# Ranks of an edge tile by signs on ScalarE and matmuls with ones, in place of comparisons and a reduction on VectorE

## The chip, the cores and the metric

The kernel runs on one core of one Trainium2 chip. The metric is device time in microseconds, the median of several executions. One further execution was recorded by the profiler; all rows come from that one.

## The reference

Four layers of a graph network on 3125 nodes with 256 channels and 50,000 edges; each layer has a graph part, an attention part and a feed-forward part. The edges are the same in all layers. The parts that matter here are the graph parts of layers 1, 2 and 3:

```python
# layer 1: sum of the messages of a node's incoming edges
self_term = x @ W
msg = x @ M
agg = jax.ops.segment_sum(msg[edge_src], edge_dst, num_segments=x.shape[0])
return jax.nn.relu(self_term + agg)
...
# layer 2: maximum over the incoming edges, needs equal nodes side by side
agg = jax.ops.segment_max(msg, dst, num_segments=n)
...
# layer 3: plain sums over both ends again
m = jax.ops.segment_sum(xt[src], dst, num_segments=n) * Binv[:, None]
```

## The kernel before

The edges are sorted once, at the beginning, into 25 groups of 125 nodes and padded to 416 tiles of 128 edges. A tile's edges belong to one group, but within a tile they stand in any order. `by_dst` is such a list: `by_dst_records` holds four words for each edge, of which word 0 is the other node and word 1 the node's number inside its group.

`sum_edges` adds gathered rows up by node. It handles the 416 tiles in 104 batches of K = 4, one batch a slot, the code unrolled over NB = 8 slots. In each slot every engine walks through its own list of phases, in the order in which the list names them. A phase with lag n works on the batch of n slots ago. The lists of the pass before:

- GpSimd: `gather`, four indirect DMAs of 128 rows of 1 KB (L453). It waits for the indices (`indexed`) and for a free buffer of eight, that is, until the batch seven or eight back has been used by TensorE.
- ScalarE: `number` (L465) turns word 0 of the batch into integers, which are the gather's indices. From batch 8 on it waits for the gather eight batches back.
- TensorE: `add_up` (L489) multiplies one-hot matrices by the gathered rows, four fp32 products, once the rows have landed. Each fp32 product has two records in the trace.
- VectorE: `choose` (L505) makes the one-hots, `collect` (L515) adds the products of the batch before to the sums.

The pass of layer 1 (`layer1`, L2544) runs `NodeOrder` beside this: for each tile, the edges are put in order of their node, with a permutation matrix. Layer 2's maximum needs this order. Its phases are appended to the lists: VectorE makes diagonal matrices of the keys (lag 0, L1662), TensorE spreads them over the partitions with a product by ones (lag 0, L1641), VectorE compares (L1668), sums up to get each edge's rank (L1671) and builds the permutation (lag 1, L1674), TensorE moves the records (lag 2, L1647), VectorE keeps them (lag 3, L1680). Everything is fp32. A copy behind the pass (L2545) puts the ordered records in place.

`reuse` is the wait for a free buffer. `max_edges` (layer 2, L1739 to L1856) is built in the same way, with ScalarE doing index conversion (L1751), scaled copies (L1758) and two PSUM copies (L1764, L1769), unrolled over four slots. ScalarE's functions in the expert stages are at L1111 and L1119.

Of the kernel before, what the change touches and what calls it, by code (L numbers as in the profile page):

```python
# [24 lines left out]
HALF_N = float(N // 2)  # L25
# [114 lines left out]
class EdgeGroups:  # L140
# [7 lines left out]
    K, B = 8, 2  # L148
# [263 lines left out]
def sum_edges(core, name, table, records, edge_group, sums, words=(None,), counted=False, beside=None):  # L412
# [10 lines left out]
    with ExitStack() as c:  # L423
# [1189 lines left out]
class NodeOrder:  # L1613
# [1 line left out]

    def __init__(self, core, name, records, ordered_records, K, unroll):
        self.core, self.name, self.records, self.ordered_records = core, name, records, ordered_records
        self.K, self.unroll = K, unroll  # L1620

    def allocate(self, c):
        nc, name, K = self.core.nc, self.name, self.K

        def sb(n, shape):
            return c.enter_context(nc.sbuf_tensor(f"{name}_{n}", shape, F32))

        self.own, self.diag = sb("own", [128, ET_MAIN]), sb("diag", [128, 2, K, 128])
        self.rank, self.perm = sb("rank", [128, K]), sb("perm", [128, 2, K, 128])
        self.own_p = c.enter_context(nc.psum_tensor(f"{name}_own_p", [128, 2, 512], F32))  # L1630
        self.moved_p = c.enter_context(nc.psum_tensor(f"{name}_moved_p", [128, 2, 512], F32))
        self.diag_made, self.own_made, self.ordered, self.moved = (
            c.enter_context(nc.semaphore(f"{name}_{n}")) for n in ("diag_made", "own_made", "ordered", "moved"))

    def tensor_phases(self, pe):
        nc, K = self.core.nc, self.K

        def spread_own(q, j):
            pe.wait_ge(self.diag_made, q + 1)
            reuse(pe, self.ordered, q, j, 2, self.unroll)  # L1640
            nc.tensor.matmul(self.own_p[:, j % 2, :], self.core.ones[:], self.diag[:, j % 2, :, :].rearrange("p k e -> p (k e)"),  # L1641
                             start=True, stop=True).then_inc(self.own_made, 1)

        def move(q, j):
            pe.wait_ge(self.ordered, q + 1)
            for k in range(K):
                ins = nc.tensor.matmul(self.moved_p[:, j % 2, 4 * k:4 * k + 4], self.perm[:, j % 2, k, :],  # L1647
                                       self.records[:, bass.ds(q * K + k, 1), :], start=True, stop=True)
            ins.then_inc(self.moved, 1)

        return [(0, spread_own), (2, move)]

    def vector_phases(self, dve):

        nc, K = self.core.nc, self.K
        v, wide_k = nc.vector, [128, K, 128]
        v.tensor_scalar(self.own[:], self.records[:, 0:ET_MAIN, 1], 128.0, self.core.row[:, 0:1], ALU.mult, ALU.add)
        dve.drain()

        def make_diag(q, j):  # L1660
            reuse(dve, self.own_made, q, j, 2, self.unroll)
            v.tensor_tensor(self.diag[:, j % 2, :, :], self.core.ident[:].unsqueeze(1).broadcast_to(wide_k),  # L1662
                            self.own[:, bass.ds(q * K, K)].unsqueeze(2).broadcast_to(wide_k), ALU.mult).then_inc(self.diag_made, 1)

        def order(q, j):
            dve.wait_ge(self.own_made, q + 1)
            lower = self.diag[:, j % 2, :, :]
            v.tensor_tensor(lower, self.own_p[:, j % 2, :].rearrange("p (k e) -> p k e", k=K),  # L1668
                            self.own[:, bass.ds(q * K, K)].unsqueeze(2).broadcast_to(wide_k), ALU.is_lt)
            dve.drain()  # L1670
            v.tensor_reduce(self.rank[:], lower, AX_X, ALU.add)  # L1671
            dve.drain()
            reuse(dve, self.moved, q, j, 2, self.unroll)
            v.tensor_tensor(self.perm[:, j % 2, :, :], self.core.col[:].unsqueeze(1).broadcast_to(wide_k),  # L1674
                            self.rank[:].unsqueeze(2).broadcast_to(wide_k), ALU.is_equal)
            dve.drain().then_inc(self.ordered, 1)

        def keep(q, j):
            dve.wait_ge(self.moved, q + 1)
            v.tensor_copy(self.ordered_records[:, bass.ds(q * K, K), :],  # L1680
                          self.moved_p[:, j % 2, 0:4 * K].rearrange("p (k w) -> p k w", w=4))

        return [(0, make_diag), (3, keep), (1, order)]


def max_edges(core, name, table, records, edge_group, best):
# [849 lines left out]
def layer1(core, w, x_t, by_dst, spare):  # L2536
    nc, x = core.nc, core.x
    table = nc.dram_tensor("l1_rows", (N, D), F32).ap()
    layer_norm(core, "l1_norm", x, None, table, x_t)
    with Scope(core, "l1") as sb:  # L2540
        sums, sums_t = sb("sums", [TP, NT, D]), sb("sums_t", [128, KC, N])
        own, other = sb("own", [128, KC, D]), sb("other", [128, KC, D])
        ordered = spare[:, 0:4 * ET_MAIN].rearrange("p (t w) -> p t w", w=4)
        sum_edges(core, "l1_edges", table, *by_dst, sums, beside=NodeOrder(core, "order_dst", by_dst[0], ordered, 4, 8))  # L2544
        small_rows(core, "l1_ordered", lambda dve, call: nc.vector.tensor_copy(by_dst[0][:, 0:ET_MAIN, :], ordered))  # L2545
# [387 lines left out]
```

## Time and profile before

| what | value |
|---|---|
| median of 3 runs | 9987.42 us (9976.68 to 9989.11) |
| profiled execution, own time | 9973.76 us |
| its span | 9971.9 us |
| TensorE busy | 5799.3 us, 58% |
| VectorE busy | 5360.2 us, 54% |
| GpSimd busy | 4124.6 us, 41% |
| ScalarE busy | 1712.6 us, 17% |
| mean granted TensorE clock | 0.738 |

No engine is busy for most of the span: the stages follow each other and each has its own limit, so shares of the whole span say little. One must go to the stage. Busy time of TensorE includes the drain of each product, which overlaps with the next one.

### The profile page before, as it was taken

What the parts mean: (1) busy time and instruction counts of PE and PEld (TensorE: products, weight loads), DVE (VectorE), ACT (ScalarE), POOL (GpSimd) and SP (SyncE); (2) the same over time, 40 slices, a digit from 0 to 9 for tenths busy, and PEclk for the clock granted to TensorE, in tenths of its full rate; (3) what the DMA queues carried; (4) which work ended last, traced back from release to release, by engine and by line L of the source; (5) the groups of instructions that cost most, each with busy time, mean ns of one, the idle gap of its engine ahead of it and who ended that gap; (6) DMA issues with size and microseconds to landing.
All of it is one profiled execution on the core that took longest, in us unless ns stands there. A gap on an engine that the chain in (4) does not pass through costs nothing. (4 is left out here: it accounts for less than half of the span.)

```text
span 9971.9 us, 121231 instructions
## 1 busy us (share of the span) xinstructions
PE 5799.3 (58%) x23677; PEld 4077.3 (41%) x23678; DVE 5360.2 (54%) x13970; ACT 1712.6 (17%) x5158; POOL 4124.6 (41%) x4116
## 2 busy tenths in 40 slices
PE   1546577646667756688574335664554545455644
PEld 0111422435445543477463335654333333343333
DVE  7997466543666443677524663333554545455442
ACT  1000255323000121344231000021000000000121
POOL 2641766213544104466002330023776747677013
PEclk6875888868666765899796665577777777677777
DMA  0001133122222112223000000012333333333112
GB/s 9 3 3 32 16 92 89 34 68 69 88 64 64 25 55 68 68 84 84 3 9 17 4 4 0 0 49 78 105 99 102 105 75 105 96 105 104 25 43 89
DMA packets 301100, 556.64 MB, mean 56 GB/s; under 512 B 94290, under 2 KB 189012, under 8 KB 300500
## 3 DMA queue, kind: packets, MB, share of 16 engines
q0 software_dynamic: 182656, 443.72, 16.7%
q1 hardware_dynamic: 118228, 110.72, 3.4%
q14 instruction: 164, 1.34, 0.0%
q8 instruction: 52, 0.85, 0.0%
HBM read 483.59 MB, written 69.14 MB: 55 GB/s over the span
## 5 line engine op out<-in xcount | busy, mean ns | idle before, releaser
L489 PE MATMUL l_edges_psum<-l_edges_rows,l_edges_pick 128*125 128x256 f32 (+1 forms) x4160 | 1532.4, 532 | 1141.9 <-issue 668.6
L489 PEld LDWEIGHTS l_edges_psum<-l_edges_rows,l_edges_pick 128*125 128x125 f32 x4160 | 1043.2, 263 | 1579.0 <-issue 1143.5
L515 DVE TENSOR_TENSOR l_conv_sums<-l_conv_sums,l_edges_psum 125x257 f32 (+1 forms) x1664 | 702.6, 422 | 916.5 <-issue 502.5
L453 POOL DMA_INDIRECT l_edges_rows<-l_rows,l_edges_index x832 | 806.4, 969 | 699.8 <-PE l_edges_psum L489 258.3
L453 POOL DMA_INDIRECT l_edges_rows<-l_table_edges,l_edges_index x832 | 788.5, 948 | 355.8 <-issue 246.1
L197 POOL DMA_INDIRECT src_groups_record_slots<-src_groups_rec_s,src_groups_slot_s x400 | 568.5, 1421 | 330.2 <-DMA src_groups_rec_s<-spare 209.2
L515 DVE TENSOR_TENSOR l_sums<-l_sums,l_edges_psum 125x512 f32 (+1 forms) x832 | 460.4, 553 | 393.1 <-issue 282.1
L1936 POOL DMA_INDIRECT l2f_edges_rows<-l2f_rows,l2f_edges_index x280 | 268.6, 959 | 787.4 <-ACT l2f_edges_index L1948 429.6
L1739 POOL DMA_INDIRECT l_edges_rows<-l_messages,l_edges_index x416 | 418.6, 1006 | 330.8 <-issue 220.6
L489 PE MATMUL l_edges_psum<-l_edges_scaled,l_edges_pick 128*125 128x512 f32 x832 | 439.3, 684 | 192.4 <-DVE l_edges_pick L505 161.2
L1963 PE MATMUL l2f_edges_turned_p<-ident,l2f_edges_score 128*125 128x128 f32 x1120 | 253.7, 422 | 444.2 <-DVEq L1994 412.2
L453 POOL DMA_INDIRECT l_edges_rows<-l_table_nodes,l_edges_index x416 | 394.1, 947 | 245.1 <-issue 122.4
L453 POOL DMA_INDIRECT l_edges_rows<-l_table_mid,l_edges_index x416 | 394.1, 947 | 231.4 <-issue 122.4
L1963 PEld LDWEIGHTS l2f_edges_turned_p<-ident,l2f_edges_score 128*125 128x125 f32 x1120 | 240.7, 328 | 457.0 <-issue 298.6
L472 ACT ACTIVATE l_edges_scaled<-l_edges_rows,by_src_records 128x256 f32<-128x256 f32 x832 | 343.1, 494 | 261.8 <-PE l_edges_psum L489 252.1
L489 PEld LDWEIGHTS l_edges_psum<-l_edges_scaled,l_edges_pick 128*125 128x125 f32 x832 | 172.8, 215 | 458.5 <-issue 237.2
L505 DVE TENSOR_SCALAR l_edges_pick<-col,by_dst_records 128x125 f32<-128x125 f32 x1248 | 282.3, 307 | 124.1 <-issue 116.4
L465 ACT CAST l_edges_index<-by_dst_records 128x4 int32 (+1 forms) x312 | 59.3, 196 | 1678.5 <-DMA l_edges_rows<-l_rows,l_edges_index 696.2
L505 DVE TENSOR_SCALAR l_edges_pick<-col,by_src_records 128x125 f32<-128x125 f32 x1248 | 282.0, 307 | 101.7 <-issue 85.1
L1807 PE MATMUL l_edges_out_p<-l_edges_back_s,l_edges_pick 128*125 128x256 f32 x832 | 275.9, 423 | 74.2 <-DVEq L1857 73.9
L1050 POOL DMA_INDIRECT l2f_experts_rows<-l2f_normed,l2f_source_i x52 | 51.0, 980 | 646.0 <-SPq L1025 624.9
L290 PE MATMUL dst_groups_placed<-dst_groups_above 125*128 125x416 f16 x800 | 212.2, 348 | 182.1 <-DVE dst_groups_above L383 182.1
(869 smaller groups left out, 11922.0 us busy)
## 6 DMA issues: line engine op xcount, KB each, us to landing
l_edges_rows<-l_rows,l_edges_index POOLq DMA_INDIRECT x832, 2.7
l_edges_rows<-l_table_edges,l_edges_index POOLq DMA_INDIRECT x832, 2.8
l0f_e_w<-in_L_ffn_W SPq DMA_DIRECT2D x16, 512.0 KB, 9.8
l_edges_rows<-l_messages,l_edges_index POOLq DMA_INDIRECT x416
l_edges_rows<-l_table_nodes,l_edges_index POOLq DMA_INDIRECT x416, 2.7
l_edges_rows<-l_table_mid,l_edges_index POOLq DMA_INDIRECT x416, 2.8
src_groups_record_slots<-src_groups_rec_s,src_groups_slot_s POOLq DMA_INDIRECT x400, 2.6
l_rows<-l_norm_out_s SPq DMA_DIRECT2D x50, 125.0 KB
```

Source lines behind the costliest of these rows:

```text
L197: self.core.nc.gpsimd.indirect_dma_start(out=self.record_slots, out_offset=bass.IndirectOffsetOnAxis(ap=self.slot_s[:, b, k:k + 1].bitcast ...
L290: ins = nc.tensor.matmul(placed[:, word, 0:et], part_hot[:, j, :], tile_hot[:, j, word, :], start=isinstance(t, int) and t == 0, stop=Fals ...
L453: nc.gpsimd.indirect_dma_start(out=rows[:, j, k, 0:D], out_offset=None, in_=table, in_offset=bass.IndirectOffsetOnAxis(ap=index[:, j, k:k ...
L465: nc.scalar.copy(index[:, j, :], records[:, bass.ds(q * K, K), 0]).then_inc(indexed, 1)
L472: ins = nc.scalar.activation(scaled[:, j % NP, k, i * D:(i + 1) * D], rows[:, j, k, :], ACT.Copy, scale=records[:, bass.ds(q * K + k, 1), ...
L489: ins = nc.tensor.matmul(psum[0:TP, j % NP, k, 0:W], pick[:, j % 4, k, :], source, start=True, stop=True)
L505: ins = v.tensor_scalar(pick[:, j % 4, k, :], core.col[:, 0:TP], records[:, bass.ds(q * K + k, 1), 1], None, ALU.is_equal)
L515: v.tensor_tensor(total, total, psum[0:TP, j % NP, k, 0:W].unsqueeze(1), ALU.add)
L1739: nc.gpsimd.indirect_dma_start(out=rows[:, j, k, :], out_offset=None, in_=table, in_offset=bass.IndirectOffsetOnAxis(ap=index[:, j, k:k + ...
L1807: nc.tensor.matmul(out_p[0:TP, k, :], pick[:, j % 2, k, :], back_s[:, j % 2, k, :], start=True, stop=True)
L1936: nc.gpsimd.indirect_dma_start(out=rows[:, j, k, :], out_offset=None, in_=table, in_offset=bass.IndirectOffsetOnAxis(ap=index[:, j, k:k + ...
L1963: ins = nc.tensor.transpose(turned_p[0:TP, k, a, :], score[:, j % 2, k, a, :], core.ident[:])
```

## The change

`NodeOrder` gets another way to the same order.

- The diagonal of the keys is made on ScalarE, with a scaled Copy of a bf16 identity, four a batch, and holds 128 times the node's number. The position within the tile comes in through a second product of one row. Both products are bf16.
- ScalarE takes the Sign of the difference between each edge's key and the others' keys, from PSUM, four activations a batch.
- The ranks are four matmuls of the signs with a column of ones. The permutation is built on VectorE from them, in fp16.
- The records moved are the two words in use, as fp16 pairs, and VectorE's keeping adds half the number of nodes back to word 0.
- Lags: spreading goes from 0 to 1, the ranks are at 2, moving goes from 2 to 3, the permutation from 1 to 3 and keeping from 3 to 4. ScalarE's new phases have lags 0 and 1 and are appended behind `number`.
- Before the loop VectorE prepares key columns, the fp16 pairs and constants; ScalarE's first Copies wait for that (`ready`).

```diff
-            run_slots(act, Q, NB, [(0, number)] + ([(2, scale)] if weighted else []))
+            run_slots(act, Q, NB, [(0, number)] + ([(2, scale)] if weighted else [])
+                      + ([] if beside is None else beside.scalar_phases(act)))
...
+    def scalar_phases(self, act):
+        nc, K = self.core.nc, self.K
+
+        def make_diag(q, j):
+            if isinstance(q, int) and q == 0:
+                act.wait_ge(self.ready, 1)
+            reuse(act, self.own_made, q, j, 2, self.unroll)
+            for k in range(K):
+                ins = nc.scalar.activation(self.diag[:, j % 2, k, :], self.ident_b[:], ACT.Copy, scale=self.high[:, bass.ds(q * K + k, 1)])
+            ins.then_inc(self.diag_made, 1)
+
+        def compare(q, j):
+            act.wait_ge(self.own_made, q + 1)
+            reuse(act, self.ranks_made, q, j, 2, self.unroll)
+            for k in range(K):
+                ins = nc.scalar.activation(self.sign[:, j % 2, k, :], self.own_p[:, j % 2, k * 128:(k + 1) * 128], ACT.Sign,
+                                           bias=self.less_own[:, bass.ds(q * K + k, 1)])
+            ins.then_inc(self.signs_made, 1)
+
+        return [(0, make_diag), (1, compare)]
...
         def spread_own(q, j):
             pe.wait_ge(self.diag_made, q + 1)
-            reuse(pe, self.ordered, q, j, 2, self.unroll)
-            nc.tensor.matmul(self.own_p[:, j % 2, :], self.core.ones[:], self.diag[:, j % 2, :, :].rearrange("p k e -> p (k e)"),
-                             start=True, stop=True).then_inc(self.own_made, 1)
+            reuse(pe, self.signs_made, q, j, 2, self.unroll)
+            nc.tensor.matmul(self.own_p[:, j % 2, :], self.ones_b[:], self.diag[:, j % 2, :, :].rearrange("p k e -> p (k e)"),
+                             start=True, stop=False)
+            nc.tensor.matmul(self.own_p[:, j % 2, :], self.ones_b[0:1, :], self.own_row[:], start=False, stop=True).then_inc(self.own_made, 1)
+
+        def rank(q, j):
+            pe.wait_ge(self.signs_made, q + 1)
+            reuse(pe, self.kept, q, j, 2, self.unroll)
+            for k in range(K):
+                ins = nc.tensor.matmul(self.moved_p[:, j % 2, 256 + k:257 + k], self.sign[:, j % 2, k, :], self.ones_b[:, 0:1], start=True, stop=True)
+            ins.then_inc(self.ranks_made, 1)
...
-        return [(0, spread_own), (2, move)]
+        return [(1, spread_own), (2, rank), (3, move)]
...
+        v.tensor_scalar(self.high, self.records[:, 0:ET_MAIN, 1], 128.0, None, ALU.mult)
+        v.tensor_scalar(self.less_own, self.records[:, 0:ET_MAIN, 1], -128.0, self.core.row[:, 0:1], ALU.mult, ALU.subtract)
+        v.tensor_scalar(self.pair[:, :, 0], self.records[:, 0:ET_MAIN, 0], -HALF_N, None, ALU.add)
+        v.tensor_copy(self.pair[:, :, 1], self.records[:, 0:ET_MAIN, 1])
...
+        dve.drain().then_inc(self.ready, 1)
 
         def order(q, j):
-            dve.wait_ge(self.own_made, q + 1)
...
-            v.tensor_reduce(self.rank[:], lower, AX_X, ALU.add)
-            dve.drain()
+            dve.wait_ge(self.ranks_made, q + 1)
             reuse(dve, self.moved, q, j, 2, self.unroll)
...
-        return [(0, make_diag), (3, keep), (1, order)]
+        return [(4, keep), (3, order)]
```

## Rows read from the trace of the kernel before

**Rows 1.** Busy time by stages: the ordering pass, then a layer 3 pass without it

```profile
core 0: us, PE busy (x) PEld busy (x) DVE busy (x) ACT busy (x) POOL busy (x), PEclk, DMA share, GB/s
2520.00:3373.00 853.00, 598.81 (x1872) 427.74 (x1872) 557.59 (x1355) 19.76 (x104) 411.57 (x416) 0.70 0.23 65
6945.00:7465.00 520.00, 290.91 (x816) 198.45 (x816) 269.29 (x821) 18.91 (x96) 393.11 (x415) 0.77 0.38 104
```

**Rows 2.** Groups of instructions by line and form, from 2528 to 3373 us

```profile
L453 POOL DMA_INDIRECT l_edges_rows<-l_rows,l_edges_index x411 | 406.8, 990 | 366.1 <-PE l_edges_psum L489 258.3 <-issue 107.8
...
L1674 DVE TENSOR_TENSOR order_dst_perm<-col,order_dst_rank 128x512 f32<-128x512 f32 x104 | 72.3, 695 | 7.8
L1662 DVE TENSOR_TENSOR order_dst_diag<-ident,order_dst_own 128x512 f32<-128x512 f32 x104 | 72.0, 692 | 21.1 <-issue 19.3
L1671 DVE TENSOR_REDUCE order_dst_rank<-order_dst_diag 128x4 f32<-128x512 f32 x104 | 71.3, 686 | 7.7
L1668 DVE TENSOR_TENSOR order_dst_diag<-order_dst_own_p,order_dst_own 128x512 f32<-128x512 f32 x104 | 70.9, 681 | 0.0
...
L465 ACT CAST l_edges_index<-by_dst_records 128x4 int32 x96 | 18.9, 197 | 696.2 <-DMA l_edges_rows<-l_rows,l_edges_index 696.2
```

**Rows 3.** Timeline of the pass's beginning: start, length, engine, [idle before]

```profile
2520.28 0.88 ACT L465 CAST l_edges_index<-by_dst_records 128x4 int32<-128x4 f32 x8 [3.77 <-PEq L535]
2521.33 0.97 POOL L453 DMA_INDIRECT l_edges_rows<-l_rows,l_edges_index  x1 [118.32 <-ACT l_edges_index L465]
...
2525.13 0.95 POOL L453 DMA_INDIRECT l_edges_rows<-l_rows,l_edges_index  x1 [0.30 <-issue]
...
2527.15 0.59 DVE L1657 TENSOR_SCALAR order_dst_own<-by_dst_records,row 128x416 f32<-128x416 f32 x1
...
2528.75 3.78 PE L489 MATMUL l_edges_psum<-l_edges_rows,l_edges_pick 128*125 128x256 f32 x8 [12.79 <-DVE l_edges_pick L505]
...
2532.32 1.91 PE L1641 MATMUL order_dst_own_p<-order_dst_diag,ones 128*128 128x512 f32 x2
```

**Rows 4.** Timeline, the picks of three consecutive batches

```profile
3000.99 1.23 DVE L505 TENSOR_SCALAR l_edges_pick<-col,by_dst_records 128x125 f32<-128x125 f32 x4 [0.28 <-issue]
...
3010.48 1.00 DVE L505 TENSOR_SCALAR l_edges_pick<-col,by_dst_records 128x125 f32<-128x125 f32 x4 [0.28 <-issue]
...
3016.84 0.87 DVE L505 TENSOR_SCALAR l_edges_pick<-col,by_dst_records 128x125 f32<-128x125 f32 x4 [0.28 <-issue]
```

**Rows 5.** The layer 2 pass: timeline, and GpSimd's wait for L1751 over the pass (us, times)

```profile
4302.20 1.01 ACT L1769 COPY l_edges_back_s<-l_edges_back_p 128x1024 f32<-128x1024 f32 x1 [3.98 <-PE l_edges_back_p L1798]
...
4303.11 0.20 ACT L1751 CAST l_edges_index<-by_dst_records 128x4 int32 x1
4303.21 1.28 ACT L1758 ACTIVATE l_edges_steps<-l_edges_step,l_edges_flag 128x128 f32<-128x128 f32 x4
...
4304.19 0.94 POOL L1739 DMA_INDIRECT l_edges_rows<-l_messages,l_edges_index  x1 [1.99 <-ACT l_edges_index L1751]
...
  ACT l_edges_index L1751: 110.2, 78
```

**Rows 6.** Groups of ScalarE instructions, whole kernel

```profile
L1119 ACT ACTIVATE l0f_experts_hidden_s<-l0f_experts_hidden_p,l0f_experts_b_s 128x128 f32<-128x128 f32 x224 | 64.0, 369 | 56.3 <-PE l0f_experts_hidden_p L1087 56.3
...
L1111 ACT ACTIVATE l0f_experts_xt<-l0f_experts_turned_p,l0f_in_shift,l0f_in_gain 128x128 f32<-128x128 f32 x112 | 45.2, 454 | 84.0 <-PE l0f_experts_turned_p L1078 84.0
...
L1119 ACT ACT_TABLE_LOAD x3 | 3.8, 1283 | 0.1
```

**Rows 7.** Timelines of layer 3 passes, gathers and TensorE's groups

```profile
6952.71 0.95 POOL L453 DMA_INDIRECT l_edges_rows<-l_table_nodes,l_edges_index  x1 [0.30 <-issue]
...
6955.60 1.98 PE L489 MATMUL l_edges_psum<-l_edges_rows,l_edges_pick 128*125 128x257 f32 x8 [1.07 <-DMA l_edges_rows<-l_table_nodes,l_edges_index]
...
7538.66 3.59 PE L489 MATMUL l_edges_psum<-l_edges_rows,l_edges_pick 128*125 128x257 f32 x8 [3.35 <-DMA l_edges_rows<-l_table_edges,l_edges_index]
```

**Rows 8.** Group of a bf16 product

```profile
L843 PE MATMUL l1f_route_counts_p<-l1f_route_member,l1f_route_ones_b 125*125 125x400 bf16 x2 | 1.1, 541 | 0.0
```

More of the change, by code:

```diff
@@ L1613, with __init__, sb @@
 class NodeOrder:
-    def __init__(self, core, name, records, ordered_records, K, unroll):
+    def __init__(self, core, name, records, ordered_records, room, K, unroll):
         self.core, self.name, self.records, self.ordered_records = core, name, records, ordered_records
-        self.K, self.unroll = K, unroll
+        self.room, self.K, self.unroll = room, K, unroll
     def allocate(self, c):
         nc, name, K = self.core.nc, self.name, self.K
[L1625 to L1629, printed above, removed]
+        def sb(n, shape, dt=F32):
+            return c.enter_context(nc.sbuf_tensor(f"{name}_{n}", shape, dt))
+        self.high, self.less_own = (self.room[:, i * ET_MAIN:(i + 1) * ET_MAIN] for i in range(2))
+        self.pair = self.room[:, 2 * ET_MAIN:3 * ET_MAIN].bitcast(F16).rearrange("p (t w) -> p t w", w=2)
+        self.ident_b, self.ones_b, self.own_row = sb("ident_b", [128, 128], BF16), sb("ones_b", [128, 128], BF16), sb("own_row", [1, K * 128], BF16)
+        self.twice_col = sb("twice_col", [128, 128])
+        self.shift = sb("shift", [128, K, 2])
+        self.diag, self.sign = sb("diag", [128, 2, K, 128], BF16), sb("sign", [128, 2, K, 128], BF16)
+        self.perm = sb("perm", [128, 2, K, 128], F16)
@@ L1630, in allocate @@
         self.own_p = c.enter_context(nc.psum_tensor(f"{name}_own_p", [128, 2, 512], F32))
         self.moved_p = c.enter_context(nc.psum_tensor(f"{name}_moved_p", [128, 2, 512], F32))
-        self.diag_made, self.own_made, self.ordered, self.moved = (
-            c.enter_context(nc.semaphore(f"{name}_{n}")) for n in ("diag_made", "own_made", "ordered", "moved"))
+        self.ready, self.diag_made, self.own_made, self.signs_made, self.ranks_made, self.ordered, self.moved, self.kept = (
+            c.enter_context(nc.semaphore(f"{name}_{n}"))
+            for n in ("ready", "diag_made", "own_made", "signs_made", "ranks_made", "ordered", "moved", "kept"))
@@ L1646, in move @@
             for k in range(K):
-                ins = nc.tensor.matmul(self.moved_p[:, j % 2, 4 * k:4 * k + 4], self.perm[:, j % 2, k, :],
-                                       self.records[:, bass.ds(q * K + k, 1), :], start=True, stop=True)
+                ins = nc.tensor.matmul(self.moved_p[:, j % 2, 2 * k:2 * k + 2], self.perm[:, j % 2, k, :],
+                                       self.pair[:, bass.ds(q * K + k, 1), :], start=True, stop=True)
             ins.then_inc(self.moved, 1)
-        return [(0, spread_own), (2, move)]
+        return [(1, spread_own), (2, rank), (3, move)]
     def vector_phases(self, dve):
@@ L1656, in vector_phases @@
         v, wide_k = nc.vector, [128, K, 128]
-        v.tensor_scalar(self.own[:], self.records[:, 0:ET_MAIN, 1], 128.0, self.core.row[:, 0:1], ALU.mult, ALU.add)
-        dve.drain()
[L1660 to L1663, printed above, removed]
@@ L1665, in order @@
-        def order(q, j):
-            dve.wait_ge(self.own_made, q + 1)
[L1667 to L1670, printed above, removed]
-            v.tensor_reduce(self.rank[:], lower, AX_X, ALU.add)
-            dve.drain()
+        v.tensor_scalar(self.high, self.records[:, 0:ET_MAIN, 1], 128.0, None, ALU.mult)
@@ new lines, in vector_phases @@
+        v.tensor_scalar(self.less_own, self.records[:, 0:ET_MAIN, 1], -128.0, self.core.row[:, 0:1], ALU.mult, ALU.subtract)
+        v.tensor_scalar(self.pair[:, :, 0], self.records[:, 0:ET_MAIN, 0], -HALF_N, None, ALU.add)
+        v.tensor_copy(self.pair[:, :, 1], self.records[:, 0:ET_MAIN, 1])
+        v.tensor_copy(self.ident_b[:], self.core.ident[:])
+        v.memset(self.ones_b[:], 1.0)
+        v.tensor_copy(self.own_row[:].rearrange("p (k e) -> p k e", k=K), self.core.col[0:1, :].unsqueeze(1).broadcast_to([1, K, 128]))
@@ L1673, in order @@
+        v.tensor_scalar(self.twice_col[:], self.core.col[:], 2.0, -127.0, ALU.mult, ALU.add)
+        v.memset(self.shift[:, :, 0], HALF_N)
+        v.memset(self.shift[:, :, 1], 0.0)
+        dve.drain().then_inc(self.ready, 1)
+        def order(q, j):
+            dve.wait_ge(self.ranks_made, q + 1)
             reuse(dve, self.moved, q, j, 2, self.unroll)
-            v.tensor_tensor(self.perm[:, j % 2, :, :], self.core.col[:].unsqueeze(1).broadcast_to(wide_k),
-                            self.rank[:].unsqueeze(2).broadcast_to(wide_k), ALU.is_equal)
@@ L1676, in order @@
-            dve.drain().then_inc(self.ordered, 1)
+            v.tensor_tensor(self.perm[:, j % 2, :, :], self.twice_col[:].unsqueeze(1).broadcast_to(wide_k),
+                            self.moved_p[:, j % 2, 256:256 + K].unsqueeze(2).broadcast_to(wide_k), ALU.is_equal).then_inc(self.ordered, 1)
         def keep(q, j):
             dve.wait_ge(self.moved, q + 1)
-            v.tensor_copy(self.ordered_records[:, bass.ds(q * K, K), :],
-                          self.moved_p[:, j % 2, 0:4 * K].rearrange("p (k w) -> p k w", w=4))
@@ L1683, in vector_phases @@
-        return [(0, make_diag), (3, keep), (1, order)]
+            v.tensor_tensor(self.ordered_records[:, bass.ds(q * K, K), :],
+                            self.moved_p[:, j % 2, 0:2 * K].rearrange("p (k w) -> p k w", w=2), self.shift[:], ALU.add).then_inc(self.kept, 1)
+        return [(4, keep), (3, order)]
 def max_edges(core, name, table, records, edge_group, best):
@@ L2542, in layer1 @@
         own, other = sb("own", [128, KC, D]), sb("other", [128, KC, D])
-        ordered = spare[:, 0:4 * ET_MAIN].rearrange("p (t w) -> p t w", w=4)
-        sum_edges(core, "l1_edges", table, *by_dst, sums, beside=NodeOrder(core, "order_dst", by_dst[0], ordered, 4, 8))
-        small_rows(core, "l1_ordered", lambda dve, call: nc.vector.tensor_copy(by_dst[0][:, 0:ET_MAIN, :], ordered))
+        ordered = spare[:, 0:2 * ET_MAIN].rearrange("p (t w) -> p t w", w=2)
+        sum_edges(core, "l1_edges", table, *by_dst, sums, beside=NodeOrder(core, "order_dst", by_dst[0], ordered, spare[:, 2 * ET_MAIN:5 * ET_MAIN], 4, 8))
+        small_rows(core, "l1_ordered", lambda dve, call: nc.vector.tensor_copy(by_dst[0][:, 0:ET_MAIN, 0:2], ordered))
         turn_rows(core, "l1_turn", sums, sums_t)
```

## The prediction

> **What bounds the kernel now.** I read the busy time by stages first, because the change touches one stage. The pass over the edges of layer 1 lasts from 2520 to 3373 us, 853 us, and carries the ordering; the layer 3 passes do the same gathering and summing without it, and the first of them, from 6945 to 7465, takes 520 us [rows 1]. Both have the same 104 batches of four tiles, so a batch costs 8.2 us here and 5.0 us there. The reader is to see that 3.2 us a batch, 333 us in all (853 - 520), is the most that any cheaper ordering could give back.
>
> What makes 5.0 us the floor is GpSimd: one gather holds it for 0.95 us, and the fourth of a batch begins 3.80 us after the first (2521.33 to 2525.13) [rows 3], 1.27 us for each; four are 5.1 us, 5.0 where the queue runs full.
>
> The groups of instructions of the stage come next [rows 2]. VectorE spends 692 + 681 + 686 + 695 ns a batch on the four wide operations of the ordering, beside four picks, four additions and a small copy. In the timeline [rows 4] VectorE goes from a pick at 3000.99 through additions, the diagonal, the comparison, the sum and the permutation to the next pick at 3010.48, then 3016.84: 9.5 us and 6.4 us for two batches, 8.0 us on average. GpSimd meanwhile sits idle until TensorE has used up a batch of rows (258 us) [rows 2]: the gathers run up to eight batches ahead and are held back by buffers, so VectorE's order of work sets the pace. ScalarE has 19 us of work in the stage and waits 696 us for gathers [rows 2]; that wait is harmless only because the number it writes is for eight batches later.
>
> **The change, part by part.** *What it takes from VectorE.* The diagonal, the comparison and the sum leave it (692 + 681 + 686 ns, with two drains of some 0.07 us between them: 2.2 us a batch). The permutation stays, 512 elements from PSUM and SBUF: the row of the comparison, which also read PSUM, was 681 ns, so 0.69 us stays. The small copy becomes an addition of half the width (0.17 us stays). Left alone, VectorE's batch would be 8.2 - 2.2 = 6.0 us.
>
> *What it takes from TensorE.* The fp32 product that spreads the keys becomes two bf16 products, and the four fp32 moving products become four 16-bit ones plus four of one column. TensorE gets less work; none of this is where the stage will be decided.
>
> *What it adds to ScalarE.* Four Copy activations of 128 x 128 and four Sign activations of 128 x 128 from PSUM a batch. The nearest rows are the four scaled copies of the layer 2 pass, 1.28 us for four [rows 5], and the 128 x 128 activations from PSUM with a bias, 369 ns each [rows 6]. So 1.28 us for the Copies, and 1.28 to 1.47 us for the Signs; I take 1.35 us. Busy time of ScalarE in the stage would go from 19 us to about 290 us, far under the span. Work is not the trouble, the order is.
>
> *What stands behind the wait.* ScalarE's list for slot s is now: the gather indices of batch s (L465), Copies of batch s, then Signs of batch s-1. The Signs wait for the spread keys of batch s-1. TensorE's list for slot s is: summing of batch s (L489, which waits until all rows of batch s have landed), then the spreading of s-1, because the spreading has moved from lag 0 to lag 1. So Signs of s-1 wait for the summing of s, which waits for the gather of s. And queued behind those Signs on ScalarE are the gather indices of batch s+1, for which GpSimd waits. The gather of s+1 therefore can't be issued before the gather of s has landed and been multiplied. Up to eight batches in flight become one. The trace already shows a small case of it: in the layer 2 pass the index conversion L1751 starts only behind a copy that had waited 3.98 us for a product of TensorE, and GpSimd sits idle 1.99 us for it [rows 5]; that is 110 us over the pass [rows 5]. There it is the depth of four and a shorter loop that keep it small.
>
> The Trainium skill, "PSUM — Partial Sum Buffer", section "Engine vs sequencer instructions", says that ScalarE, VectorE and GpSimd take their queues strictly first in, first out. By it nothing on ScalarE can overtake a waiting Sign, so the serial loop must appear; rows 5 agree.
>
> *The loop, from one index conversion to the next.*
> - conversion to first gather, start to start: 4303.11 to 4304.19 = 1.08 us [rows 5]
> - first to fourth gather issue: 3.80 us [rows 3]
> - fourth issue to TensorE's start on the rows: 6952.71 to 6955.60 = 2.89 us [rows 7]
> - summing until the next product can start: 2528.75 to 2532.32 = 3.57 us with the clock at 1.2 GHz [rows 3]. At 2.4 GHz the group of eight lasts 1.98 us, not 3.78 [rows 7], which gives about 1.8 us
> - two bf16 products of 512 columns: the nearest bf16 row has 400 columns and 541 ns [rows 8]. 112 columns more at 1.2 GHz are 0.09 us, and the second adds 512 / 1.2 GHz = 0.43 us behind the first: 1.1 us (0.55 us at the high clock, half of it)
> - Signs: 1.35 us.
>
> The semaphores' own travel is inside these start-to-start times except behind the spreading, where I take nothing. The sum is 13.8 us with the clock at 1.2 GHz and 11.5 us at 2.4 GHz. TensorE would idle for some 7.5 us of each loop. After idle times of 12.8 us the group took 3.78, after 3.35 us 3.59, after 1.07 us 1.98 [rows 3, 7], so the beginning of each group is at the low level. A rise inside the group is possible, so I take 13.6 us. Other work of a batch lies beside it: VectorE's 6.0 us, the Copies and the one-column and moving products fall into the 7.7 us in which the gather is on its way. If that cover were missing, the Copies would add 1.28 us.
>
> *Ends of the stage.* The first index conversion stays at 2520.3. The Copies of batch 0 now wait for VectorE's preparations: they start at 2527.15, and where one operation of 416 columns took 0.59 us [rows 3] there are now ten short ones, most of them shorter, together about 3.3 us (ten such rows would be 5.9 us); with 1.3 us of Copies the second conversion comes at about 2531.7. Then 102 loops of 13.6 us = 1387 us, then the gather, sum, spread and Signs of the last batches (13.5 us) and one rank, permute, move and keep (about 5 us): 3937. Before, the stage ended at 3373. The difference is +564 us. The copy behind the stage halves in width, and I leave out its gain of under a microsecond.
>
> All later stages use the same records in the same form and move as a block. Sum: the profiled execution is 9973.8 us (span 9971.9), so 10538 us. The median of the three runs is 9987.4, 13.7 us above the profiled execution; on that basis I predict 10550 us, 5.6% slower.
>
> **The rivals.**
> 1. *Table loads on top.* If Copy and Sign did not share a table of ScalarE, each batch would swap twice. A load is 1283 ns [rows 6]. The one ahead of the Copies is covered by the gather, the one ahead of the Signs is in the loop: 103 x 1.28 = 132 us, total 10680 us. Against it: in the expert stages an Identity (L1111, x112) and a Gelu (L1119, x224) take turns with three loads at the line of the Gelu and none at that of the Identity [rows 6]. The Trainium skill, "ScalarE: Activation LUTs", section "Table sets: the hidden batching unit", says that a switch of set costs about 2.7 us and that cheap functions such as copy are in every set; by its price two switches outside any cover would be an estimated 560 us more, by its second sentence none. The trace's load is 1.28 us, and the measurement counts. Chance 4%.
> 2. *The clock stays high.* Every group of products runs at 2.4 GHz: 11.5 us a loop, 102 x 2.1 = 214 us less, 10336 us. Against it the 3.6 to 3.8 us after long idle times. Mixed outcomes between are part of the main case. Chance 5%.
> 3. *The relief of VectorE decides (faster).* The mechanism is the queue depth: if index conversions still ran eight batches ahead of the Signs' wait, the stage would be set by VectorE at 6.0 us a batch, 104 x 2.2 = 229 us less, 9760 us. It decides when ScalarE's loop through the gather is shorter than VectorE's 6.0 us. The loop holds 3.80 us of issues, 2.89 us of landing and 1.8 us of summing even at best, 8.5 us, and so it can't as I read the lists. Chance 4%.
> 4. *A draw.* The loop lands at the old 8.2 us, if gather landing and the summing overlapped in a way that I have not seen: 9987 us. Chance 2%.
>
> **How the numbers follow.** The main case, 10550 us with 13.6 us a loop, has 85%. Its own range is 12.3 to 14.2 us a loop, 10417 to 10611 us. The whole range reaches down towards the high clock and up towards the table loads: 10380 to 10650 us. For this kernel 0.2% (20 us) is about what a measurement can tell from no change. Slower by more: 85 + 4 + 5 = 94%; within: 2%; faster: 4%.
>
> **What would show it.** In the profile after: GpSimd idle about 8.9 us before the first gather of each batch, released by the index conversion L465, instead of 258 us released by L489; ScalarE's Signs idle for the spread keys, and L465's wait for gathers gone; the stage from 2520 to about 3940 us; TensorE's granted clock nearer to 0.5 there than to the 0.70 of before; VectorE's wide operations down from four to one. If GpSimd's gathers keep their pitch of under 1.3 us through several batches, the serial loop is not there and the forecast falls. If the loop is there with other lengths, the term to look at is the summing at the low clock.

## The result

The changed kernel takes 10543.1 us (median of 4 runs, 10535.9 to 10543.8) against 9982.2 us for the kernel before, run beside it (9976.7 to 9989.1). The ratio is 1.056, with a 95% interval of 1.0542 to 1.0578: slower by 561 us. The forecast was 10550 us.

The whole loss is in the ordering pass. The busy time of that stretch, in the columns of [rows 1]:

```profile
2523.00:3944.00 1421.00, 497.09 (x1834) 312.31 (x1872) 356.05 (x1051) 248.65 (x936) 393.34 (x416) 0.61 0.14 38
```

It takes 1421 us where it took 853, and every engine but ScalarE has less to do than before. TensorE, the busiest, is busy for 35% of it. That is the picture of a serial loop: the engines take turns.

The groups of instructions in the stretch 2520 to 3935, to be read against [rows 2]:

```profile
L453 POOL DMA_INDIRECT l_edges_rows<-l_rows,l_edges_index x416 | 393.3, 946 | 1131.1 <-ACT l_edges_index L465 1030.5 <-issue 100.6
...
L1650 ACT ACTIVATE order_dst_diag<-order_dst_ident_b,spare 128x128 bf16<-128x128 bf16 x416 | 134.2, 411 | 9.3 <-DVEq L1703 9.3
L1657 ACT ACTIVATE order_dst_sign<-order_dst_own_p,spare 128x128 bf16<-128x128 f32 x408 | 116.4, 368 | 1147.1 <-PE order_dst_own_p L1671 1021.0 <-PE order_dst_moved_p L1677 126.0
...
L1708 DVE TENSOR_TENSOR order_dst_perm<-order_dst_twice_col,order_dst_moved_p 128x512 f16<-128x512 f32 x101 | 69.5, 688 | 1.1 <-issue 0.3
...
L465 ACT CAST l_edges_index<-by_dst_records 128x4 int32 x88 | 18.6, 212 | 0.0
```

The reader is to see three things. GpSimd, which waited 258 us for row buffers that TensorE had to free [rows 2], now waits 1030 us for the index conversion L465 (118 of them before the pass begins). L465 itself waits for nothing (0.0), where it had waited 696 us for gathers: it stands in ScalarE's queue behind the Signs L1657, and these wait 1021 us for TensorE's spreading. So the wait shows at the Sign, its cause lies in the gather, and the one who pays is again the gather. VectorE keeps one wide operation of four.

One loop of the timeline, all engines that take part, from one index conversion to the next:

```profile
3005.45 0.21 ACT L465 CAST l_edges_index<-by_dst_records 128x4 int32 x1
...
3006.63 0.94 POOL L453 DMA_INDIRECT l_edges_rows<-l_rows,l_edges_index  x1 [8.93 <-ACT l_edges_index L465]
...
3010.38 0.95 POOL L453 DMA_INDIRECT l_edges_rows<-l_rows,l_edges_index  x1 [0.30 <-issue]
...
3013.19 3.75 PE L490 MATMUL l_edges_psum<-l_edges_rows,l_edges_pick 128*125 128x256 f32 x8 [8.62 <-issue]
...
3017.30 0.60 PE L1671 MATMUL order_dst_own_p<-order_dst_own_row,order_dst_ones_b 1*128 1x512 bf16 x1 [0.36 <-issue]
...
3018.05 1.14 ACT L1657 ACTIVATE order_dst_sign<-order_dst_own_p,spare 128x128 bf16<-128x128 f32 x4 [11.22 <-PE order_dst_own_p L1671]
...
3019.06 0.21 ACT L465 CAST l_edges_index<-by_dst_records 128x4 int32 x1
```

3005.45 to 3019.06 is 13.61 us. Over the pass, from the first permutation to the last (2560.7 to 3942.9, 103 steps), it is 13.42 us a batch; before it was 8.08 (2537.1 to 3369.8). In what follows, the us a batch are always taken so. This measure puts the loop itself a little low, since the last three permutations follow one another 1.1 us apart, when no gather is left to wait for. From the second batch's first gather to the last batch's (2534.56 to 3925.60, 102 loops) it is 13.64 us.

### The profile page after: what moved, and what is told of

Same layout as the page of the kernel before. It is cut to its first block and busy times, and to the rows that moved or that the text cites. A ratio compares the mean times of both kernels' runs of the same rounds, so it can differ in the third digit from the quotient of the medians.

```text
span 10541.4 us, 122321 instructions
## 1 busy us (share of the span) xinstructions
PE 5695.7 (54%) x23639; PEld 3967.8 (38%) x23678; DVE 5157.8 (49%) x13667; ACT 1941.9 (18%) x5990; POOL 4105.1 (39%) x4116
## 5 line engine op out<-in xcount | busy, mean ns | idle before, releaser
L490 PE MATMUL l_edges_psum<-l_edges_rows,l_edges_pick 128*125 128x256 f32 (+1 forms) x4160 | 1587.9, 548 | 1968.2 <-issue 1470.1
L490 PEld LDWEIGHTS l_edges_psum<-l_edges_rows,l_edges_pick 128*125 128x125 f32 x4160 | 1078.2, 272 | 2414.4 <-issue 1999.8
L1657 ACT ACTIVATE order_dst_sign<-order_dst_own_p,spare 128x128 bf16<-128x128 f32 x416 | 118.6, 368 | 1160.4 <-PE order_dst_own_p L1671 1034.4
```

Source lines behind the costliest of these rows:

```text
L490: ins = nc.tensor.matmul(psum[0:TP, j % NP, k, 0:W], pick[:, j % 4, k, :], source, start=True, stop=True)
L1657: ins = nc.scalar.activation(self.sign[:, j % 2, k, :], self.own_p[:, j % 2, k * 128:(k + 1) * 128], ACT.Sign, bias=self.less_own[:, bass. ...
```

## The experiments

All were compared with the kernel before, run beside them on the same chip; its medians there were 9976 to 9988 us. The times of e2, e9 and e10 are medians of 4 runs, that of e11 of 10; the other experiments ran once.

| run | us | us a batch |
|---|---|---|
| before | 9982 | 8.08 |
| changed | 10543 | 13.42 |
| e4, kernel before with the bare wait | 10513.7 | 13.17 |
| e7, kernel before with the lag alone | 10064.8 | 8.93 |
| e1, changed, index one batch ahead | 9833.4 | 6.68 |
| e3, changed, spreading at lag 0 | 9844.2 | 6.78 |
| e9, changed, two ahead | 9671.1 | 5.10 |
| e2, changed, four ahead | 9673.3 | 5.08 |
| e8, kernel before, four ahead | 9974.5 | 8.08 |
| e5, changed, TensorE kept busy | 10410.1 | 12.22 |
| e6, changed, Signs twice | 10627.3 | 14.25 |
| e10, e2 with one wide operation more | 9701.7 | 5.40 |
| e11, kernel before, diagonal early | 9951.3 | 7.87 |

**The wait by itself (e4).** The ordering stays as it was, on VectorE in fp32. ScalarE only waits.

```diff
             run_slots(act, Q, NB, [(0, number)] + ([(2, scale)] if weighted else [])
+                      + ([] if beside is None else [(1, lambda q, j: act.wait_ge(beside.own_made, q + 1))]))
...
-        return [(0, spread_own), (2, move)]
+        return [(1, spread_own), (2, move)]
```

> The kernel before with its fp32 ordering wholly on VectorE, and two things alone taken from the change: the spreading product moved from lag 0 to lag 1 on TensorE, and on ScalarE, behind the index conversion, a bare wait for the spread keys of the batch before. ScalarE does no work for it. Serial-loop theory: the loop is that of the changed kernel without the Signs and with an fp32 spreading of about 1.9 us in place of 1.2: about 13.2 us a batch, the execution at 10450 to 10520 us. Rival (the loss is ScalarE's or TensorE's new work, the wait is covered by gathers that run ahead): within 50 us of the kernel before plus what the lag alone costs.

10513.7 us, 13.17 us a batch. The waits of the pass:

```profile
ACT l_edges_index L465 <- PE order_dst_own_p L1642: 1332.3, 102, 17.8
POOL l_edges_rows L453 <- ACT l_edges_index L465: 977.8, 103, 118.2
```

A wait without any work behind it, and the lag, bring 529 us (against 9985.1 beside it) of the 561, although VectorE's relief is missing from this kernel. So the loss doesn't need ScalarE's eight activations.

**The lag by itself (e7).** The same without ScalarE's wait, the second half of the edit above alone.

> The kernel before with only the spreading product moved from lag 0 to lag 1 on TensorE; ScalarE as it was. Serial-loop theory: gathers still run ahead, GpSimd never waits for the index conversion; VectorE's comparison now waits for the summing of the same slot, so a batch is some 9 us in place of 8.2 (pick 1.0, summing 3.6 or 2.0, spreading 1.9, compare to permute 2.3), the execution 9980 to 10080 us. Rival (the lag and not ScalarE's wait makes the loss): 10400 us or more.

10064.8 us, 8.93 us a batch: as the theory had it. GpSimd waits for row buffers as before, and for the index only ahead of its first gather:

```profile
POOL l_edges_rows L453 <- PE l_edges_psum L489: 354.2, 87, 6.9
...
POOL l_edges_rows L453 <- ACT l_edges_index L465: 119.9, 1, 119.9
```

The lag costs 80 us. It puts VectorE's comparison behind the summing of its slot, and VectorE now waits 85 us for the spreading product there, where it had waited for none [rows 2]. The other 450 us of e4 come with ScalarE's wait.

**More gathers under way (e1, e9, e2).** ScalarE's index conversion runs `ahead` batches early, with 1, 2 and 4; the records are padded, so that the last ones read harmless words.

```diff
+            ahead = 1 if beside is not None else 0
+
+            def number_of(n, jn):
+                if not (isinstance(n, int) and n < NB):
+                    act.wait_ge(gathered[jn], (n - jn) * (16 * K // NB))
+                nc.scalar.copy(index[:, jn, :], records[:, bass.ds(n * K, K), 0]).then_inc(indexed, 1)
+
             def number(q, j):
-                if not (isinstance(q, int) and q < NB):
-                    act.wait_ge(gathered[j], (q - j) * (16 * K // NB))
-                nc.scalar.copy(index[:, j, :], records[:, bass.ds(q * K, K), 0]).then_inc(indexed, 1)
+                if ahead and isinstance(q, int) and q == 0:
+                    for n in range(ahead):
+                        number_of(n, n)
+                number_of(q + ahead, (j + ahead) % NB)
```

> The changed kernel, with ScalarE's index conversion running one batch ahead of its place, so that two gathers may be under way. Serial-loop theory: the same loop of 13.6 us now serves two batches, 6.8 us a batch, so 102 x 6.8 = 694 us less than the changed kernel: 9850 us. If TensorE's and VectorE's own order bounds it first, 7 to 7.5 us and 9870 to 9920 us. Rival (the loop's length comes from slow ScalarE work or a slow clock that every batch pays): 10300 us or more.

> The changed kernel, with the index conversion two batches ahead, three gathers under way. Depth theory: the loop of about 13.6 us shared by three is 4.5 us, below GpSimd's 5.0, so the time is that of four ahead, 9673 us, or a little more, up to 9720 us, as a late batch finds less reserve. Rival (the gain grows with each batch of depth): 9750 us.

> The changed kernel, with ScalarE's index conversion four batches ahead, five gathers under way at most. Serial-loop theory: 13.6 / 5 us is below every other limit, VectorE with 6.0 us a batch becomes the bound, and the execution comes to 9760 us, some 220 below the kernel before. Rival (relief of VectorE is worth nothing because TensorE and VectorE wait for each other): 9900 to 9990 us.

One ahead gives 6.68 us a batch, half of 13.4. In most of the pass the first gathers of the batches start 5.0 and 8.6 us apart by turns, together the 13.6 us of the one loop, which now serves two batches. Two and four ahead give 5.10 and 5.08: the loop shared by three is under GpSimd's 5.0 us, and more depth brings nothing. Both beat the kernel before: e2 with a ratio of 0.9687 (0.9671 to 0.9703), e9 with 0.9687 (0.967 to 0.9703), 312 and 317 us less. GpSimd's group in e2 shows that it hardly waits for any other engine:

```profile
L453 POOL DMA_INDIRECT l_edges_rows<-l_rows,l_edges_index x411 | 391.4, 952 | 126.0 <-issue 116.6 <-ACT l_edges_index L467 7.0 <-PE l_edges_psum L498 2.4
```

The depth theory holds at every point. The level does not: 9760 us was expected for VectorE's 6.0 us a batch, and 9673 came. More on this at e10 and e11.

**The same depth by another edit (e3).** The spreading goes back to lag 0, `[(0, spread_own), (2, rank), (3, move)]`.

> The changed kernel, with TensorE's spreading product back at lag 0, all else as changed. The Signs of a batch then wait for the summing of that batch and not of the next, so two gathers can be under way. Serial-loop theory: the same as one batch ahead, 6.8 to 6.9 us a batch, 9830 to 9860 us. Rival (only running the index conversion ahead helps, by taking its wait on old gathers away): 10500 us.

9844.2 us, 6.78 us a batch, as with one ahead. It is the number of gathers under way that counts, not how it comes about. Here too the gathers come 5.0 and 8.6 to 8.7 us apart by turns. With e4 and e7 it says that the loss needs both parts of the edit: the lag without ScalarE's wait costs 80 us, and ScalarE's wait and work without the lag, with VectorE's relief, leave the kernel 140 us faster than before.

**Control (e8).** Four ahead in the kernel before.

> The kernel before, with ScalarE's index conversion four batches ahead. Control: there the conversions are not behind any wait for TensorE, GpSimd waits for free row buffers, so nothing changes: 9985 us within 20. Rival (running ahead is a gain of its own, which would explain part of the 870 us that it gave the changed kernel): 9900 us or less.

9974.5 us against 9984.2 beside it, and the same 8.08 us a batch. The 10 us are no more than the kernel before varies by. Running ahead is no gain of its own.

**The Signs as a term (e6).**

```diff
             for k in range(K):
                 ins = nc.scalar.activation(self.sign[...
+            for k in range(K):
+                ins = nc.scalar.activation(self.extra[:, j % 2, k, :], self.own_p[:, j % 2, k * 128:(k + 1) * 128], ACT.Sign,
+                                           bias=self.less_own[:, bass.ds(q * K + k, 1)])
             ins.then_inc(self.signs_made, 1)
```

> The changed kernel, with the four Signs of each batch done a second time into an unused tile before the signal. Serial-loop theory: four Signs are a term of the loop at 1.14 us (the Signs of the changed kernel's trace), so 102 x 1.14 = 116 us more: 10660 us. Rival (ScalarE's work has cover, only its wait counts): unchanged, 10543 us.

10627.3 us: 84 us more, 0.83 us a batch, not 1.14. The Signs are in the loop. Their price is less than their length, as the timeline of this kernel shows:

```profile
3004.48 1.14 ACT L1657 ACTIVATE order_dst_sign<-order_dst_own_p,spare 128x128 bf16<-128x128 f32 x4 [11.24 <-PE order_dst_own_p L1674]
3005.49 1.16 ACT L1660 ACTIVATE order_dst_extra<-order_dst_own_p,spare 128x128 bf16<-128x128 f32 x4
3006.49 0.24 ACT L465 CAST l_edges_index<-by_dst_records 128x4 int32 x1
```

The conversion comes 2.01 us after the first Sign instead of 1.01, so four Signs are a term of 1.0 us; over the pass's 102 loops this step grew from a mean of 1.01 to 2.02 us. The loop by its gathers grew by 0.84 only (13.64 to 14.48), because the way from the start of the summing to the first Sign became shorter, 4.56 us in the mean where it had been 4.75: in more of the loops TensorE's summing ran shorter than its usual 3.75 us.

**The clock as a term (e5).** TensorE gets six unused fp32 products of 512 columns at the end of each slot.

```diff
+        def idle_products(q, j):
+            reuse(pe, self.signs_made, q, j, 2, self.unroll)
+            for _ in range(6):
+                nc.tensor.matmul(self.own_p[:, j % 2, 0:512], self.core.ident[:], self.core.wide_zeros[:, 0:128].unsqueeze(1).broadcast_to([128, 4, 128]),
+                                 start=True, stop=True)
+
-        return [(1, spread_own), (2, rank), (3, move)]
+        return [(1, spread_own), (2, rank), (3, move), (0, idle_products)]
```

> The changed kernel, with six fp32 products of 512 columns (of zeros, results unused) at the end of each of TensorE's slots, where it waits 8.6 us for the gather. Clock theory (the summing takes 3.75 us in each loop because TensorE idles before it and is granted 1.2 GHz): the six take some 5.1 us at 2.4 GHz, inside the wait, the summing falls to about 2.0 us and the spreading by 0.4 us, the loop from 13.6 to 11.5 us, the execution to 10330 to 10380 us. Rival (3.75 us is what the summing costs after a fresh landing, whatever the clock): no gain, 10540 us or more; six products at 1.2 GHz are 10.2 us and would lengthen the loop to 15 us, 10700 us.

10410.1 us, 12.22 us a batch, 133 us won by giving TensorE useless work. From its timeline, two loops that follow each other:

```profile
3000.31 2.56 PE L490 MATMUL l_edges_psum<-l_edges_rows,l_edges_pick 128*125 128x256 f32 x8 [3.25 <-issue]
...
3004.00 7.56 PE L1690 MATMUL order_dst_own_p<-wide_zeros,ident 128*128 128x512 f32 x12
...
3012.74 1.99 PE L490 MATMUL l_edges_psum<-l_edges_rows,l_edges_pick 128*125 128x256 f32 x8 [1.18 <-DMA l_edges_rows<-l_rows,l_edges_index]
```

After 1.2 us of idle time the eight products take 1.99 us, after 3.3 us 2.56, and without the filling, after 8.6 us, 3.75. Idle time alone does not set it: in the kernel before, 3.35 us of it went with 3.59 us [rows 7]. The clock is a real term of up to 1.8 us in the summing. The gain lies there and nowhere else: from the start of the summing to the first Sign it is 3.48 us in the mean of the loops, where it was 4.75, and the other steps of the loop are as they were. Not all of it came back, because the filling itself fell partly to the low level (7.56 us for six) and left different gaps in different loops.

**Does VectorE or GpSimd bound the good version (e10)?** e2 with the permutation's operation done twice.

```diff
+            v.tensor_tensor(self.extra[:, j % 2, :, :], self.twice_col[:].unsqueeze(1).broadcast_to(wide_k),
+                            self.moved_p[:, j % 2, 256:256 + K].unsqueeze(2).broadcast_to(wide_k), ALU.is_equal)
             v.tensor_tensor(self.perm[:, j % 2, :, :], self.twice_col[:]...
```

> The changed kernel with the index conversion four batches ahead, and the permutation's wide operation on VectorE (0.69 us) done twice, once into an unused tile. If GpSimd is the bound there at 5.0 us and VectorE has slack: 9673 us, unchanged within 20. If VectorE is the bound: 104 x 0.69 = 72 us more, 9745 us.

9701.7 us, 28 us more than e2, of 72 that the operation costs. Neither expectation is met cleanly: some 0.4 us a batch (72 less 28, over 104 batches) are absorbed. In e2 GpSimd is the first bound. If VectorE sets the 5.40 us a batch of e10, it stands close behind in e2, with an estimated 4.7 us a batch (5.40 less 0.69).

**Where VectorE's relief came from (e11).** In the kernel before, the diagonal is made ahead of the additions: the list is pick, diagonal, additions, keep, order.

```diff
-            run_slots(dve, Q, NB, [(0, choose), (1, collect)] + ([] if beside is None else beside.vector_phases(dve)))
+            phases = [] if beside is None else beside.vector_phases(dve)
+            run_slots(dve, Q, NB, [(0, choose)] + phases[:1] + [(1, collect)] + phases[1:])
```

> The kernel before, with VectorE's diagonal moved ahead of the additions of the batch before (list: pick, diagonal, additions, keep, compare, sum, permute), nothing else. Question: why relief of 2.2 us a batch on VectorE, with the gathers free, gave 3.1 us (8.2 to 5.1). Mutual-wait theory: in the kernel before TensorE idles for the diagonal (157 us at its product, 340 us with the weight load), its next summing stands behind that, and VectorE waits for the summing; with the diagonal early this goes and the batch falls from 8.1 us towards VectorE's own 6.4 to 7.0 us, the execution to 9800 to 9890 us. Rival (VectorE's own work and its register loads fill the 8.1 us): 9970 to 9990 us, unchanged.

9951.3 us, ratio 0.9975 (0.9966 to 0.9985), 7.87 us a batch. The gain is real and small, and the mutual-wait theory falls for the most part. The waits of TensorE and VectorE for each other in this kernel, over the pass:

```profile
PE l_edges_psum L489 <- DVE l_edges_pick L505: 286.1, 94, 5.4
...
DVE l_sums L515 <- PE l_edges_psum L489: 67.6, 32, 2.3
```

In the kernel before, the same view has:

```profile
PE order_dst_own_p L1641 <- DVE order_dst_diag L1662: 157.3, 51, 3.9
...
PE l_edges_psum L489 <- DVE l_edges_pick L505: 92.9, 60, 12.8
```

TensorE no longer waits for the diagonal (157 us), but for the pick instead, 286 us where it had been 93. VectorE itself waits 68 us for TensorE, where it had waited 86 (in the first row of its groups below); all its other idle time but 2 us is ahead of instructions for which the profile shows no wait. By this its own list sets the pace, and an earlier diagonal only moves TensorE's wait. What fills the list shows in its groups. Before, the two rows that are not in [rows 2]:

```profile
L515 DVE TENSOR_TENSOR l_sums<-l_sums,l_edges_psum 125x256 f32 x416 | 174.9, 420 | 193.2 <-issue 106.0 <-PE l_edges_psum L489 86.4
...
L505 DVE TENSOR_SCALAR l_edges_pick<-col,by_dst_records 128x125 f32<-128x125 f32 x416 | 93.9, 303 | 61.7 <-issue 59.5
```

and in e2 the same two and the permutation:

```profile
L524 DVE TENSOR_TENSOR l_sums<-l_sums,l_edges_psum 125x256 f32 x416 | 174.8, 420 | 176.5 <-issue 145.4 <-PE l_edges_psum L498 31.0
L514 DVE TENSOR_SCALAR l_edges_pick<-col,by_dst_records 128x125 f32<-128x125 f32 x416 | 92.4, 307 | 0.4
L1716 DVE TENSOR_TENSOR order_dst_perm<-order_dst_twice_col,order_dst_moved_p 128x512 f16<-128x512 f32 x104 | 71.5, 688 | 1.1 <-issue 0.3
```

The three operations that left were 72.0 + 71.3 + 70.9 = 214 us with 21.1 + 7.7 = 29 us of idle time before them [rows 2]. Beside that, idle time before the pick fell from 61.7 to 0.4 us, before the permutation from 7.8 to 1.1, before the additions from 193.2 to 176.5; the keep's rose by 22 us, and small differences add 2. Together 308 us. The pass, from first to last permutation, went from 832.7 to 523.3 us, 309 less. So the pass gained 3.0 us a batch where 2.2 had been forecast, and GpSimd holds it there, so that VectorE's own relief may be larger still. The largest part missing from the forecast is the 61 us of idle time before the pick.

## Why the prediction was right, and where it was not

**The place and the mechanism: right.** The gather of a batch can't be issued before the one ahead has been summed, as argued from the lists of ScalarE and TensorE. e4 makes nearly the same loss with the bare wait and the lag, e1 and e3 halve the time of a batch with two gathers under way, and e9 and e2 take it down to GpSimd's own 5.0 us. The Trainium skill's page "PSUM — Partial Sum Buffer", section "Engine vs sequencer instructions", has ScalarE's queue as strictly first in, first out; the trace agrees, L465 starts 1.01 to 1.17 us after the first of four Signs in every one of the pass's 102 loops and never earlier.

**The loop: right as a sum, with terms off that partly cancelled.** By the timeline above:

| term | forecast | measured |
|---|---|---|
| conversion to first gather | 1.08 | 1.18 |
| first to fourth issue | 3.80 | 3.75 |
| fourth issue to summing | 2.89 | 2.81 |
| summing to first spreading product | 3.57 | 3.54 |
| spreading to Signs | 1.1 | 1.31 |
| Signs to conversion | 1.35 | 1.01 |
| sum | 13.8 | 13.6 |

The measured terms come from 3005.45, 3006.63, 3010.38, 3013.19, 3018.05 and 3019.06. The first spreading product of this loop left no matmul record, so the split between the fourth and fifth term is taken from the loop ahead of it:

```profile
2999.59 3.75 PE L490 MATMUL l_edges_psum<-l_edges_rows,l_edges_pick 128*125 128x256 f32 x8 [8.62 <-issue]
...
3003.13 0.63 PE L1669 MATMUL order_dst_own_p<-order_dst_diag,order_dst_ones_b 128*128 128x512 bf16 x1
...
3003.69 0.10 PEld L1671 LDWEIGHTS order_dst_own_p<-order_dst_own_row,order_dst_ones_b 1*128 1x128 bf16 x1 [0.84 <-issue]
3003.69 0.60 PE L1671 MATMUL order_dst_own_p<-order_dst_own_row,order_dst_ones_b 1*128 1x512 bf16 x1
...
3004.44 1.14 ACT L1657 ACTIVATE order_dst_sign<-order_dst_own_p,spare 128x128 bf16<-128x128 f32 x4 [11.22 <-PE order_dst_own_p L1671]
```

Between the first product's start and the second's lie 0.56 us where 0.43 had been taken, and the Signs start 0.15 us after the second's end, for which nothing had been taken. The Signs cost less because four of them took 1.14 us and not 1.35, and because the conversion begins 0.13 us before the group's end. Over all 102 loops the means are 1.16, 3.80 and 2.91 us, 4.75 for the fourth and fifth term together, and 1.01: 13.64 us. The forecast came to 13.8 and took 13.6 because the clock might rise inside a group. The summing took 3.75 us in the median, so that reason did not hold in most loops; the shorter Signs brought the 0.2 us, and that the loop came out at 13.6 is in this part luck. TensorE's idle time of "some 7.5 us" a loop was 8.6; the forecast's own terms from the conversion to the landed rows are already 7.8. And the two batches in rows 4 are 7.9 us on average, not 8.0. Nothing was added up from either.

**The clock: right in the loop, wrong as a sign.** The eight products took 3.75 us, the low level, as taken. But "granted clock nearer to 0.5 than to the 0.70 of before" did not come: the stretch has 0.61. Busy times of one loop in pieces (the granted clock is the third number from the right):

```profile
2999.60:3003.10 3.50, 3.50 (x8) 2.58 (x9) 0.00 (x0) 0.00 (x0) 0.00 (x0) 0.50 0.00 0
3003.20:3004.50 1.30, 1.30 (x11) 0.36 (x9) 0.83 (x2) 0.06 (x1) 0.00 (x0) 0.61 0.00 0
3004.50:3008.00 3.50, 0.08 (x4) 0.00 (x0) 2.56 (x9) 2.33 (x9) 1.06 (x2) 0.95 0.00 0
3008.00:3013.10 5.10, 0.00 (x0) 0.00 (x0) 0.00 (x0) 0.00 (x0) 2.72 (x3) 0.50 0.36 103
3013.20:3016.90 3.70, 3.70 (x8) 2.61 (x9) 0.00 (x0) 0.00 (x0) 0.00 (x0) 0.50 0.00 0
```

The clock does rise, to 0.95, but when the products are all but done, and it is back at 0.50 before the next ones. The mean of a stretch counts this idle time too, so it isn't the clock at which the work ran.

**The ends: right.** The pass ended at 3944 (3937 forecast). It also began 2.6 us later than before, in the stages ahead that the change doesn't touch. The second conversion came at 2533.6 (2531.7 forecast), the 102 loops took 1391 us (1387), and the rest 19.7 us (18.5).

**The relief of VectorE: wrong in size.** "Left alone, VectorE's batch would be 8.2 - 2.2 = 6.0 us", and from it 9760 us for the third rival. With the wait taken away the pass ran at 5.1 us a batch and the execution at 9673 us. The step took 2.2 us of instructions off and left all idle time of the old list standing; the account above shows 3.0 us, with the idle time before the pick as the largest part missing. It didn't touch the forecast, since the loop was far above either number.

**The other rivals.** There is no table load between Copy and Sign: the whole execution has 22 loads before and 22 after, none at the lines of the new functions. The rival had priced a switch by the length of the load instruction alone (1.28 us); as none came, no run here shows what a whole switch would have cost. The clock did not stay high, and the draw did not come.

## What to carry to other kernels

Before a wait is put on an engine, list what stands behind it in that engine's queue and who waits for that; a wait without any work, with the lag it came with, cost 530 us here, because the indices of the next gather stood behind it. In a software pipeline, count how many transfers can be under way after the edit: loop length divided by that number is the new floor, as long as no engine's own work is longer. Here a small edit that makes the transfers' indices two batches earlier turned a loss of 561 us into a gain of 317. When work is taken off an engine, look at the idle time before the instructions that stay, too.

## What the runs showed of the hardware

- In the kernel before, VectorE's idle time before the pick comes mostly (some 36 of 62 us) in ten single pieces of 3.4 to 4.0 us, one about every 66 us, which is eight batches and the length of the unrolled loop. Two of them from VectorE's timeline:

```profile
2706.05 0.87 DVE L505 TENSOR_SCALAR l_edges_pick<-col,by_dst_records 128x125 f32<-128x125 f32 x4 [3.41 <-issue]
...
2771.84 0.87 DVE L505 TENSOR_SCALAR l_edges_pick<-col,by_dst_records 128x125 f32<-128x125 f32 x4 [3.41 <-issue]
```

In e2, and in the changed kernel, the idle time before all 416 picks is 0.4 us together. VectorE's instruction list is shorter there, but what makes the turn free was not tried, and it stays open.
- Before the first addition of every second batch VectorE stands idle for 2.1 to 2.8 us, in the kernel before and in e2 (1.6 to 2.2 us in e10). The kernel loads the group numbers of two batches into registers at that place; whether this is what takes the time was not taken apart.
- In the loop taken apart above, TensorE's clock rose only when the products were nearly over (0.50 during the summing, 0.95 in the 3.5 us behind the last of them), so the summing ran at the low level although the mean of the pass was 0.61. Over the pass the eight products took 3.75 us in the median, and 3.39 us at the least.
